# Graph network on one core: the final shift moved from the last stage into the feed-forward stages, and the last stage in a new order

## The chip, the cores and the metric

The kernel runs on one core of a Trainium2 chip. The metric is the device time of one execution in microseconds. A core has TensorE (PE, matrix products and transposes), VectorE (DVE), ScalarE (ACT), GpSimd (POOL), and SyncE (SP), which here only issues transfers. SBUF is the working memory of 128 partitions, PSUM the eight banks into which TensorE writes.

## The reference, cut to what matters

There are 10000 nodes of 512 features and 10000 edges. A first layer passes messages over the edges and adds its result to `x`; these rows, here called x1, are the residual of the second part. That part normalises x1, applies two attention layers with batch norms and feed-forward parts, a final layer norm, and adds:

```python
for l in range(L):                      # L = 2
    ...
    x = _batchnorm(x + attn, g1[l], beta1[l])
    ff = jax.nn.relu(x @ W1[l].T + b1[l]) @ W2[l].T + b2[l]
    x = _batchnorm(x + ff, g2[l], beta2[l])
return _layernorm(x, ln_g, ln_b)
...
x = x + _L1_gnn_ref(h, edge_index, ...)
```

So the output is x1 + layernorm(x) * ln_g + ln_b. The shift ln_b ("final shift") is one row of 512 numbers, added to all 10000 rows.

## The kernel before

The 10000 rows are 80 tiles of 125 rows (`PARTS`), 20 groups (`GROUPS`) of 4 tiles (`GROUP`). The features of all nodes lie transposed in SBUF as `xT` (128 partitions x 4 chunks x 10000 columns; `KC` = 4). The rows x1 lie in a scratch table in DRAM (`T.x1`); they are written early, in the stage that ends the first layer, and read in the last stage alone. The program is a sequence of stages; each is one or more blocks in which the engines run their own instruction lists and meet at the end. Within a block they are held together by semaphores that the code waits on and counts down by hand; no scheduler orders anything. In every block the order on an engine is the order of the code, and a wait holds all that stands behind it on that engine.

`norm_feed_forward` (line 2093) runs once in each of the two layers. Its first block makes the batch norm's scale and the scaled weights. Its second works through 20 groups, unrolled. TensorE makes the hidden values of group g+1 (line 2240), then the outputs of group g (lines 2252, 2253). ScalarE applies relu (2206) and rounds a copy (2212), GpSimd subtracts to get the low part (2227), which TensorE needs before the outputs. VectorE adds each output chunk to xT with scalar_tensor_tensor (2274) and takes batch-norm statistics (2281), four of each a group. SP and the DMA engines have nothing to do in this block.

`batchnorm` (2048) follows, a few small operations. After the second layer comes `finish` (2296), the last stage:

- SP loads gain and shift rows, each broadcast to 125 partitions (2318), waits for both, signals, and then loads x1 in groups of four tiles into two slots and stores them when both pairs of a slot are summed: store g, wait until it has landed, load g+2 into the same slot (2326, 2331). `rows_dma` (59 to 62) makes two transfers of each, one for 112 rows and one for 13, so a group's x1 is 1.02 MB in 896 + 104 KB.
- ScalarE makes `column`, the batch-normed xT of one pair of tiles, in 8 instructions of 128x125 (2394). It waits for `column_free`, which VectorE gives for the first time only after the gain row's signal. `norm` (2404) normalises a tile from PSUM into `z` with VectorE's and GpSimd's results.
- TensorE transposes the columns of a pair into two banks of `psZ` (2437); there are four banks.
- VectorE alternates `add` for a pair (2465: z times gain; 2472: x1 plus z) and `statistics` for a later pair (2452, 2457).
- GpSimd alternates `shifted` (2368: x1 plus shift, a pair of tiles) and `scales` (2352, 2353, 2356, 2360: from mean and variance to scale and offset).

Of the kernel before, what the change touches and what calls it, by code (L numbers as in the profile page):

```python
# [2092 lines left out]
def norm_feed_forward(chip, sb, ps, T, xT, gain, shift, w1, b1, w2, b2):  # L2093
# [96 lines left out]
    hid, parts_ = sb("hid", [2 * FF, 2, cols_n]), sb("hid_parts", [2 * FF, 2, cols_n], F32R)  # L2190

# [3 lines left out]
    with nc.Block() as block:  # L2195

# [23 lines left out]
        @block.gpsimd  # L2220
        def _(pool):
            pool.sem_inc(s["hid_free"], 2)
            for g in range(GROUPS):
# [72 lines left out]
def finish(chip, sb, ps, T, xT, gain, shift, out):  # L2296
# [3 lines left out]
    column = sb("column", [128, 2, 2, KC, PARTS])  # L2300
    gain_row, shift_row = sb("gain_row", [PARTS, D]), sb("shift_row", [PARTS, D])
# [3 lines left out]
    psZ = ps("psZ", 4, [128, D])  # L2305
    done, adone, pooled = chip.sem("dve_done"), chip.sem("act_done"), chip.sem("pool_done")
    names = ("column_ready", "column_free", "psZ_ready", "psZ_free", "var_ready", "normed", "z_ready", "z_free", "sum_ready")
# [5 lines left out]
    with nc.Block() as block:  # L2313

        @block.sync
        def _(sp):
            for o, i_ in ((gain_row, gain), (shift_row, shift)):
                sp.dma_start(o[:], i_.unsqueeze(0).to_broadcast([PARTS, D])).then_inc(chip.sem("bias_in"), 16)
            sp.wait_ge(chip.sem("bias_in"), 32)
            sp.sem_inc(chip.sem("bias_in"), -32)  # L2320
            sp.sem_inc(chip.sem("gains_here"), 1)
            sp.sem_inc(chip.sem("shifts_here"), 1)

            def load(g, b):
                sp.wait_ge(stored[b], ROWS_DMA)
                sp.sem_inc(stored[b], -ROWS_DMA)
                rows_dma(sp, x1[:, b], t_in[:, ds(g * GROUP, GROUP)], x_in[b])

            def store(g, b):
                sp.wait_ge(sum_done[b], 2)  # L2330
                sp.sem_inc(sum_done[b], -2)
                rows_dma(sp, t_out[:, ds(g * GROUP, GROUP)], x1[:, b], stored[b])

            for b in range(2):
                sp.sem_inc(stored[b], ROWS_DMA)
                load(b, b)
            with sp.Fori(0, GROUPS // 2 - 1) as i:
                for b in range(2):
                    store(i * 2 + b, b)
                    load(i * 2 + b + 2, b)  # L2340
            for b in range(2):
                store(GROUPS - 2 + b, b)
            for b in range(2):
                sp.wait_ge(stored[b], ROWS_DMA)
                sp.sem_inc(stored[b], -ROWS_DMA)

        @block.gpsimd
        def _(pool):
            def scales(u):
# [12 lines left out]
            pool.wait_ge(chip.sem("shifts_here"), 1)  # L2362
            pool.sem_inc(chip.sem("shifts_here"), -1)
            scales(0)
# [6 lines left out]
            with pool.Fori(0, GROUPS // 2 - 1):  # L2371
                for b in range(2):
                    pool.wait_ge(x_in[b], ROWS_DMA)
                    pool.sem_inc(x_in[b], -ROWS_DMA)
                    for u in range(2):
                        shifted(b, u)
                        scales(1 - u)
            for b in range(2):
                pool.wait_ge(x_in[b], ROWS_DMA)
                pool.sem_inc(x_in[b], -ROWS_DMA)  # L2380
                for u in range(2):
                    shifted(b, u)
                    if (b, u) != (1, 1):
                        scales(1 - u)

        @block.scalar
        def _(act):
            def columns(pair, u):
                act.wait_ge(s["column_free"], 1)
                act.sem_inc(s["column_free"], -1)  # L2390
                for k in range(2):
                    for c in range(KC):

                        column_op = nc.scalar.activation(column[:, u, k, c], xT[:, c, ds((pair * 2 + k) * PARTS, PARTS)],
                                                         ACT.Identity, bias=T.bn_off[:, c:c + 1], scale=T.bn_scale[:, c:c + 1])
                        column_op.then_inc(s["column_ready"], 1)

            def norm(u):
# [4 lines left out]
                for k in range(2):  # L2403
                    nc.scalar.activation(z[:, u, k], psZ[2 * u + k][0:PARTS], ACT.Identity, bias=off[:, u, k:k + 1],
# [5 lines left out]

            act.sem_inc(s["psZ_free"], 2)
            columns(0, 0)
            columns(1, 1)
            with act.Fori(0, PAIRS // 2 - 1) as i:
                for u in range(2):
                    norm(u)
                    columns(i * 2 + u + 2, u)
            norm(0)
            norm(1)
            act.wait_ge(s["psZ_free"], 2)  # L2420
            act.sem_inc(s["psZ_free"], -2)
# [6 lines left out]
        def _(pe):  # L2428
            with pe.Fori(0, PAIRS // 2):
                for u in range(2):  # L2430
                    pe.wait_ge(s["psZ_free"], 1)
                    pe.sem_inc(s["psZ_free"], -1)
                    for k in range(2):
                        pe.wait_ge(s["column_ready"], KC)
                        pe.sem_inc(s["column_ready"], -KC)  # L2435
                        for c in range(KC):
                            last = nc.tensor.transpose(psZ[2 * u + k][0:PARTS, c * 128:(c + 1) * 128], column[:, u, k, c],  # L2437
                                                       T.ident[:])
                        last.then_inc(s["psZ_ready"], 1)

        @block.vector
        def _(dve):
            dve.wait_ge(chip.sem("gains_here"), 1)
            dve.sem_inc(chip.sem("gains_here"), -1)
            dve.sem_inc(s["z_free"], 2)
            dve.sem_inc(s["column_free"], 2)

            def statistics(u):
                for k in range(2):
                    dve.wait_ge(s["psZ_ready"], 1)  # L2450
                    dve.sem_inc(s["psZ_ready"], -1)
                    nc.vector.bn_stats(out=stats[:, k], in_=psZ[2 * u + k][0:PARTS]).then_inc(done, 1)
                dve.sem_inc(s["column_free"], 1)
                dve.wait_ge(done, 2)
                dve.sem_inc(done, -2)
                for k in range(2):
                    nc.vector.bn_aggr(out=mv[:, u, k], in_=stats[:, k]).then_inc(done, 1)
                dve.wait_ge(done, 2)
# [3 lines left out]
            def add(b, u):  # L2462
# [4 lines left out]
                dve.wait_ge(s["sum_ready"], 1)  # L2467
                dve.sem_inc(s["sum_ready"], -1)
# [3 lines left out]
                nc.vector.tensor_tensor(rows, rows, z[:, u], ALU.add).then_inc(done, 1)  # L2472
                dve.wait_ge(done, 1)
# [3 lines left out]


            statistics(0)
            statistics(1)  # L2480
            with dve.Fori(0, GROUPS // 2 - 1):
                for b in range(2):
                    for u in range(2):
                        add(b, u)
                        statistics(u)
            for b in range(2):
                for u in range(2):
                    add(b, u)
                    if b == 0:
                        statistics(u)  # L2490
# [6 lines left out]
def program(nc, A, out, scratch):  # L2497
    ctx = ExitStack()
    with ctx:
# [61 lines left out]
        for layer in range(LAYERS):  # L2561
# [7 lines left out]
            with ExitStack() as norms:  # L2569
# [3 lines left out]
                with chip.stage() as stage:  # L2573
                    norm_feed_forward(chip, *allocator(stage), T, xT, A.g1[layer], A.beta1[layer], A.ff1[layer], A.ffb1[layer],
                                      A.ff2[layer], A.ffb2[layer])
                with chip.stage() as stage:
                    batchnorm(chip, allocator(stage)[0], T, A.g2[layer], A.beta2[layer])
        with chip.stage() as stage:
            finish(chip, *allocator(stage), T, xT, A.ln_g, A.ln_b, out)
# [40 lines left out]
```

## Time and profile before

| | us |
|---|---|
| median of 3 runs | 4343.14 (4335.89 to 4351.41) |
| the profiled execution | 4343.24 |
| its span, first to last instruction | 4341.1 |
| busy in it: PE / DVE / POOL / ACT | 3024.7 / 2077.4 / 1854.7 / 1449.1 |
| mean granted TensorE clock | 0.824 |

Times in the trace are microseconds from the start of the span. The two feed-forward stages lie at about 2552 to 2672 and 3948 to 4068, the last stage at 4074.9 to 4341.1. A row of the timeline has start, duration, engine, line, operation, output<-input, the count of merged instructions, and in brackets the idle time of the engine ahead of it with what ended it. "DVEq" is VectorE's sequencer, which handles waits and semaphores.

### The profile page before, as it was taken

How to read it: one execution, taken by the hardware profiler on the slowest of the kernel's cores; microseconds unless marked ns; L12 is line 12 of the kernel's file. 1: busy time of each engine (PE TensorE's matmuls, PEld its weight loads, DVE VectorE, ACT ScalarE, POOL GpSimd, SP SyncE). 2: the span in 40 equal slices, each digit the busy share in tenths (PEclk: the TensorE clock that was granted, in tenths of full speed). 3: DMA queues.
4: the chain of work that ended last, by engine and by line, in shares of the span. 5: the costliest groups of instructions: out<-in, count | busy, mean ns of one | idle time of the engine just before them, and what ended most of it. 6: DMA issues, size and time to landing. Idle time of an engine off the chain costs nothing. (4 is left out here: it accounts for less than half of the span.)

```text
span 4341.1 us, 60196 instructions
## 1 busy us (share of the span) xinstructions
PE 3024.7 (70%) x13010; PEld 2349.5 (54%) x13010; DVE 2077.4 (48%) x3630; ACT 1449.1 (33%) x2237; POOL 1854.7 (43%) x1565
## 2 busy tenths in 40 slices
PE   4963222646759989788499467999978849947533
PEld 3951111545547767566388344777755638734332
DVE  2532212645542212355566577432245556567766
ACT  2542220006753334233133012333323313301476
POOL 1336645461110034577388011004467738701498
PEclk9995555557779999899799678999989979967755
DMA  5754442026742222577244420232257724451255
GB/s 174 214 167 80 94 105 33 1 35 190 213 141 85 92 87 91 145 222 214 82 131 131 136 71 20 92 99 79 92 165 209 218 72 131 121 153 46 62 163 158
DMA packets 318018, 522.40 MB, mean 120 GB/s; under 512 B 164437, under 2 KB 176090, under 8 KB 300187
## 3 DMA queue, kind: packets, MB, share of 16 engines
q1 hardware_dynamic: 131888, 355.87, 27.2%
q0 software_dynamic: 186048, 165.69, 16.1%
q14 instruction: 61, 0.49, 0.0%
q8 instruction: 21, 0.34, 0.0%
HBM read 273.35 MB, written 262.22 MB: 123 GB/s over the span
## 5 line engine op out<-in xcount | busy, mean ns | idle before, releaser
L1624 PE MATMUL psP<-w_high,x_high 128*125 128x512 f32 x1920 | 777.0, 405 | 205.8 <-PEq L1620 204.9
L1624 PE MATMUL psP<-w_high,x_low 128*125 128x512 f32 x1920 | 764.8, 398 | 0.0
L1624 PE MATMUL psP<-w_low,x_high 128*125 128x512 f32 x1920 | 763.2, 397 | 0.0
L1576 DVE TENSOR_TENSOR x_low<-xT,x_high 128x1000 fp32r<-128x1000 f32 (+1 forms) x320 | 300.5, 940 | 735.7 <-DVEq L1574 735.7
L1534 ACT ACTIVATE row<-psP 125x512 f32<-125x512 f32 x480 | 287.8, 599 | 806.9 <-ACTq L1533 806.9
L1624 PEld LDWEIGHTS psP<-w_high,x_high 128*125 128x125 f32 x1920 | 360.0, 187 | 350.6 <-issue 265.9
L1568 POOL TENSOR_TENSOR row<-row,bias_row 125x512 f32<-125x512 f32 x160 | 206.9, 1293 | 783.9 <-POOLq L1567 783.9
L1624 PEld LDWEIGHTS psP<-w_high,x_low 128*125 128x125 f32 x1920 | 359.8, 187 | 93.0
L1624 PEld LDWEIGHTS psP<-w_low,x_high 128*125 128x125 f32 x1920 | 360.7, 188 | 85.1
L1524 ACT ACTIVATE x_high<-xT 128x1000 fp32r (+3 forms) x320 | 266.0, 833 | 165.2 <-ACTq L1519 137.8
L570 PE MATMUL psR<-edge,same 125*125 125x256 f32 x160 | 74.4, 645 | 306.3 <-PEq L568 306.3
L1816 POOL DMA_INDIRECT v_rows<-v,src_i x160 | 211.9, 1325 | 173.2 <-issue 163.2
L1948 PE MATMUL psY<-wo_high,a_high 128*125 128x512 f32 x640 | 266.6, 417 | 0.1
L1659 POOL DMA_INDIRECT q_rows<-q,dst_ext x160 | 215.1, 1344 | 120.2 <-issue 88.6
L1948 PE MATMUL psY<-wo_high,a_low 128*125 128x512 f32 x640 | 253.7, 396 | 0.0
L1948 PE MATMUL psY<-wo_low,a_high 128*125 128x512 f32 x640 | 252.7, 395 | 0.0
L1824 POOL DMA_INDIRECT agg<-y_rows,row_i x160 | 208.3, 1302 | 69.6 <-issue 47.2
L1659 POOL DMA_INDIRECT k_rows<-k,src_i x160 | 214.0, 1337 | 49.0 <-issue 45.9
L2016 PE MATMUL psT_x<-ident,attn_rows 125*128 125x125 f32 x640 | 129.1, 387 | 150.1 <-PEq L2014 133.3
L737 POOL DMA_INDIRECT agg_l<-summed,scatter_i x80 | 162.7, 2034 | 145.0 <-DMA agg_l<-summed,scatter_i 86.0
L570 PEld LDWEIGHTS psR<-edge,same 125*125 125x125 f32 x160 | 49.7, 326 | 321.9 <-issue 310.6
L2437 PE MATMUL psZ<-ident,column 128*125 128x128 f32 x320 | 95.0, 451 | 167.1 <-PEq L2435 167.1
(287 smaller groups left out, 5714.7 us busy)
## 6 DMA issues: line engine op xcount, KB each, us to landing
k<-row SPq DMA_DIRECT2D x160, 224.0 KB
q<-row SPq DMA_DIRECT2D x160, 224.0 KB
v<-row SPq DMA_DIRECT2D x160, 224.0 KB
attn_rows<-agg SPq DMA_DIRECT2D x40, 896.0 KB
agg_l<-xT SPq DMA_DIRECT2D x40, 448.0 KB
agg<-xT SPq DMA_DIRECT2D x20, 896.0 KB
xin_d<-in_x SPq DMA_DIRECT2D x40, 448.0 KB
x_rows<-xin_d SPq DMA_DIRECT2D x20, 896.0 KB
```

Source lines behind the costliest of these rows:

```text
L570: last = nc.tensor.matmul(psR[2 * b + j // 2][0:PARTS, j % 2], same[:, b, j], edge[:, b, j].rearrange("p a f -> p (a f)"), start=True, sto ...
L737: nc.gpsimd.indirect_dma_start(out=T.agg_l0[j % 2][:, :], out_offset=bass.IndirectOffsetOnAxis(ap=scatter_i[:, b, j:j + 1], axis=0), in_=s ...
L1524: nc.scalar.activation(x_high[:, b], xs, ACT.Copy).then_inc(s["high_done"], 1)
L1534: nc.scalar.activation(row[:, b], psP[n][0:PARTS], ACT.Copy).then_inc(adone, 1)
L1568: nc.gpsimd.tensor_tensor(row[:, b], row[:, b], bias_row[:], ALU.add).then_inc(row_ready[b], 1)
L1576: nc.vector.tensor_tensor(x_low[:, b], xs, x_high[:, b], ALU.subtract).then_inc(s["split_ready"], 1)
L1624: last = nc.tensor.matmul(psP[k % 4][0:PARTS], x[:, b, c, j * PARTS:(j + 1) * PARTS], w[:, c], start=n == 0, stop=n == len(parts) - 1)
L1659: nc.gpsimd.indirect_dma_start(out=rows[:, b], out_offset=None, in_=table[:, :], in_offset=bass.IndirectOffsetOnAxis(ap=index, axis=0), bo ...
L1816: nc.gpsimd.indirect_dma_start(out=v[:, n], out_offset=None, in_=T.v[:, :], in_offset=bass.IndirectOffsetOnAxis(ap=T.src_i[:, t:t + 1], ax ...
L1824: nc.gpsimd.indirect_dma_start(out=T.agg[:, :], out_offset=bass.IndirectOffsetOnAxis(ap=T.row_i[:, t:t + 1], axis=0), in_=y[:, n], in_offs ...
L1948: last = nc.tensor.matmul(psY[b][0:PARTS], a[:, b, c], w[:, c], start=k == 0, stop=k == len(parts) - 1)
L2016: last = nc.tensor.transpose(psT[b][c][:, j * PARTS:(j + 1) * PARTS], rows[:, b, j, c * 128:(c + 1) * 128], T.ident[0:PARTS, 0:PARTS])
```

## The change

The shift addition leaves the last stage. In each feed-forward stage GpSimd now does it for 20 of the 40 pairs of tiles, one after each of its subtractions; SP loads a pair of x1 tiles from the table, and stores it back there, over three slots. In the last stage GpSimd keeps the power and the product, and VectorE takes over the two tiny operations ahead of them. ScalarE makes the columns of a whole group in 4 instructions of 128x500; the PSUM banks are eight in place of four; VectorE's order is taken apart so that each step is statistics of a later pair, scaling, aggregates, addition, moments. The gain row's transfer is issued first and waited for after the first two loads, and VectorE waits for it only ahead of its first scaling.

```diff
 def norm_feed_forward(..., final_shift, first_pair):
+    x1, shift_row = sb("x1_rows", [PARTS, 3, 2, D]), sb("shift_row", [PARTS, D])
...
+        @block.sync
+        def _(sp):
+            def load(u):
+                sp.wait_ge(x1_out[u % 3], ROWS_DMA)
+                sp.sem_inc(x1_out[u % 3], -ROWS_DMA)
+                rows_dma(sp, x1[:, u % 3], x1_pair(u), x1_in[u % 3])
+            def store(u):
+                sp.wait_ge(x1_shifted[u % 3], 1)
+                sp.sem_inc(x1_shifted[u % 3], -1)
+                rows_dma(sp, x1_pair(u), x1[:, u % 3], x1_out[u % 3])
+            sp.dma_start(shift_row[:], final_shift.unsqueeze(0).to_broadcast([PARTS, D])).then_inc(chip.sem("shift_in"), 16)
+            for n in range(3):
+                sp.sem_inc(x1_out[n], ROWS_DMA)
+            load(0)
+            load(1)
+            for u in range(GROUPS):
+                if u + 2 < GROUPS:
+                    load(u + 2)
+                store(u)
...
         @block.gpsimd
         def _(pool):
+            def shifted(u):
+                pool.wait_ge(x1_in[u % 3], ROWS_DMA)
+                pool.sem_inc(x1_in[u % 3], -ROWS_DMA)
+                rows = x1[:, u % 3]
+                nc.gpsimd.tensor_tensor(rows, rows, shift_row[:].unsqueeze(1).to_broadcast([PARTS, 2, D]), ALU.add)\
+                    .then_inc(pooled, 1)
+                pool.wait_ge(pooled, 1)
+                pool.sem_inc(pooled, -1)
+                pool.sem_inc(x1_shifted[u % 3], 1)
+            pool.wait_ge(chip.sem("shift_in"), 16)
...
                 pool.sem_inc(s["hid_low_ready"], 1)
                 pool.sem_inc(s["hid_free"], 1)
+                shifted(g)
...
 def finish(...):
-    column = sb("column", [128, 2, 2, KC, PARTS])
+    column = sb("column", [128, 2, KC, GROUP * PARTS])
-    psZ = ps("psZ", 4, [128, D])
+    psZ = ps("psZ", 8, [128, D])
...
             def scales(u):
-                nc.gpsimd.tensor_scalar(rstd[:, u], mv[:, u, :, 1], LN_EPS, None, ALU.add).then_inc(pooled, 1)
-                nc.gpsimd.tensor_scalar(off[:, u], mv[:, u, :, 0], -1.0, None, ALU.mult).then_inc(pooled, 1)
-                pool.wait_ge(pooled, 2)
-                pool.sem_inc(pooled, -2)
...
-            def shifted(b, u):
-                rows = x1[:, b, 2 * u:2 * u + 2]
-                nc.gpsimd.tensor_tensor(rows, rows, shift_row[:].unsqueeze(1).to_broadcast([PARTS, 2, D]), ALU.add)\
-                    .then_inc(s["sum_ready"], 1)
...
+            def columns(g, b, chunks):
+                for c in chunks:
+                    nc.scalar.activation(column[:, b, c], xT[:, c, ds(g * (GROUP * PARTS), GROUP * PARTS)], ACT.Identity,
+                                         bias=T.bn_off[:, c:c + 1], scale=T.bn_scale[:, c:c + 1]).then_inc(s["column_ready"], 1)
...
+            act.sem_inc(s["psZ_free"], 4)
+            columns(0, 0, range(KC))
+            columns(1, 1, range(KC))
+            with act.Fori(0, GROUPS // 2 - 1) as i:
+                for b in range(2):
+                    norm(b, 0)
+                    act.wait_ge(s["column_free"], 1)
+                    act.sem_inc(s["column_free"], -1)
+                    columns(i * 2 + b + 2, b, (0, 1))
+                    norm(b, 1)
+                    columns(i * 2 + b + 2, b, (2, 3))
...
+            def moments(u):
+                dve.wait_ge(done, 2)
+                dve.sem_inc(done, -2)
+                nc.vector.tensor_scalar(rstd[:, u], mv[:, u, :, 1], LN_EPS, None, ALU.add).then_inc(done, 1)
+                nc.vector.tensor_scalar(off[:, u], mv[:, u, :, 0], -1.0, None, ALU.mult).then_inc(done, 1)
...
+            def step(b, u):
+                statistics(1 - b, u)
+                scaled(u)
+                aggregates(u)
+                added(b, u)
+                moments(u)
+                added_done(b, u)
+                moments_done()
```

## Rows read from the trace of the kernel before

**Rows 1.** Windows: stretch, length, busy us (and instructions) by engine, granted clock, DMA share, GB/s.

```profile
4074.90:4341.10 266.20, 94.98 (x320) 73.54 (x320) 165.56 (x240) 184.43 (x400) 223.32 (x200) 0.50 0.54 156
...
3970.00:4050.00 80.00, 80.00 (x250) 47.04 (x249) 77.44 (x125) 20.77 (x32) 19.20 (x16) 1.00 0.00 1
```

**Rows 2.** Timeline of one pair in the last stage, VectorE and GpSimd.

```profile
4203.47 1.22 DVE L2465 TENSOR_TENSOR z<-z,gain_row 125x1024 f32<-125x1024 f32 x1 [0.35 <-DVEq L2464]
4203.67 1.11 POOL L2352 TENSOR_SCALAR rstd_z<-mv_z 125x2 f32<-125x2 f32 x1
4204.84 1.23 DVE L2472 TENSOR_TENSOR x<-x,z 125x1024 f32<-125x1024 f32 x1
4204.86 1.29 POOL L2353 TENSOR_SCALAR off_z<-mv_z 125x2 f32<-125x2 f32 x1
...
4206.33 0.71 POOL L2356 TENSOR_TENSOR rstd_z<-rstd_z,minus_half 125x2 f32<-125x2 f32 x1 [0.18 <-POOLq L2355]
...
4207.22 0.20 POOL L2360 TENSOR_TENSOR off_z<-off_z,rstd_z 125x2 f32<-125x2 f32 x1 [0.18 <-POOLq L2359]
```

**Rows 3.** One line: instructions, min/median/max ns, first and last start, GpSimd's shift addition.

```profile
L2368 POOL TENSOR_TENSOR x<-x,shift_row x40: 2342/2346/2356, 4089.3 to 4330.7; 125x1024 f32<-125x1024 f32 x40
```

**Rows 4.** Timeline of the start of the last stage.

```profile
4074.90 0.28 SPq L2318 DMA_DIRECT2D gain_row<-in_ln_g  x1
...
4081.37 6.22 ACT L2394 ACTIVATE column<-xT,bn_off,bn_scale 128x125 f32<-128x125 f32 x16 [22.03 <-ACTq L2390]
...
4084.48 0.70 DVE L2452 BATCH_NORM_STATS2 stats_z<-psZ 125x6 f32<-125x512 f32 x1 [13.24 <-DVEq L2451]
...
4087.46 0.24 POOL L2352 TENSOR_SCALAR rstd_z<-mv_z 125x2 f32<-125x2 f32 x1 [12.94 <-POOLq L2351]
```

**Rows 5.** Timeline of the end of the last stage.

```profile
4334.32 1.23 DVE L2472 TENSOR_TENSOR x<-x,z 125x1024 f32<-125x1024 f32 x1
```

**Rows 6.** Groups of instructions by line and form: count, busy us, mean ns; one by line.

```profile
L2452 DVE BATCH_NORM_STATS2 stats_z<-psZ 125x6 f32<-125x512 f32 x65 | 45.4, 699 | 40.3 <-DVEq L2451 40.3
...
L2457 DVE BATCH_NORM_AGGREGATE mv_z<-stats_z 125x2 f32<-125x6 f32 x64 | 7.9, 165 | 4.7
...
L2171 DVE TENSOR_SCALAR bn_scale<-bn_mv x2: 170/170/170, 2551.0 to 3947.4; 128x4 f32<-128x4 f32 x2
...
L1265 ACT ACTIVATE h_d<-xin_d,shift_d,rstd_d 125x512 f32<-125x512 f32 x80 | 62.4, 804 | 3.8 <-ACTq L1262 3.8
L2404 ACT ACTIVATE z<-psZ,off_z,rstd_z 125x512 f32<-125x512 f32 x80 | 57.9, 774 | 47.2 <-ACTq L2402 47.2
```

**Rows 7.** Single lines of both feed-forward stages, min/median/max ns.

```profile
L2227 POOL TENSOR_TENSOR hid_parts<-hid,hid_parts x40: 1238/1244/1252, 2566.4 to 4059.5; 64x500 fp32r<-64x500 f32 x40
...
L2274 DVE SCALAR_TENSOR_TENSOR xT<-xT,bn_scale,psY_f x160: 710/720/736, 2568.9 to 4066.3; 128x500 f32<-128x500 f32 x160
...
L2281 DVE BATCH_NORM_STATS2 bn_stats<-xT x160: 655/672/682, 2570.2 to 4067.5; 128x6 f32<-128x500 f32 x160
```

**Rows 8.** Timeline inside and at the end of the second feed-forward stage.

```profile
4008.10 1.24 POOL L2227 TENSOR_TENSOR hid_parts<-hid,hid_parts 64x500 fp32r<-64x500 f32 x1 [4.21 <-POOLq L2226]
...
4010.54 0.78 PE L2252 MATMUL psY_f<-hid_parts,w_high 128*128 128x500 f32 x1
...
4012.98 1.25 POOL L2227 TENSOR_TENSOR hid_parts<-hid,hid_parts 64x500 fp32r<-64x500 f32 x1 [3.64 <-POOLq L2226]
...
4059.51 1.24 POOL L2227 TENSOR_TENSOR hid_parts<-hid,hid_parts 64x500 fp32r<-64x500 f32 x1 [3.93 <-POOLq L2226]
...
4066.89 1.25 DVE L2281 BATCH_NORM_STATS2 bn_stats<-xT 128x6 f32<-128x500 f32 x2
```

**Rows 9.** SP's issues in the last stage, and a window in which a store moves.

```profile
4200.33 0.34 SPq L61 DMA_DIRECT2D out<-x  x1
...
4205.59 0.34 SPq L61 DMA_DIRECT2D x<-x_rows  x1
...
4201.00:4204.00 3.00, 0.88 (x4) 0.58 (x3) 1.68 (x5) 2.03 (x4) 2.83 (x3) 0.50 0.97 314
```

More of the change, by code:

```diff
@@ L2195, in norm_feed_forward @@
     with nc.Block() as block:
+        @block.sync
[17 more added lines that the diff above has]
+                store(u)
+            for n in range(3):
+                sp.wait_ge(x1_out[n], ROWS_DMA)
+                sp.sem_inc(x1_out[n], -ROWS_DMA)
         @block.scalar
@@ L2409, in norm @@
                 act.sem_inc(s["z_ready"], 1)
[L2411 to L2421, printed above, removed]
+            act.sem_inc(s["psZ_free"], 4)
[9 more added lines that the diff above has]
+                    columns(i * 2 + b + 2, b, (2, 3))
+            for b in range(2):
+                norm(b, 0)
+                norm(b, 1)
+            act.wait_ge(s["psZ_free"], 4)
+            act.sem_inc(s["psZ_free"], -4)
             act.wait_ge(s["column_free"], 2)
@@ L2428, in _, with statistics @@
         def _(pe):
[L2429 to L2439, printed above, removed]
+            with pe.Fori(0, GROUPS // 2):
+                for b in range(2):
+                    pe.wait_ge(s["column_ready"], KC)
+                    pe.sem_inc(s["column_ready"], -KC)
+                    for u in range(2):
+                        pe.wait_ge(s["psZ_free"], 1)
+                        pe.sem_inc(s["psZ_free"], -1)
+                        for k in range(2):
+                            j = 2 * u + k
+                            for c in range(KC):
+                                last = nc.tensor.transpose(psZ[4 * b + j][0:PARTS, c * 128:(c + 1) * 128],
+                                                           column[:, b, c, j * PARTS:(j + 1) * PARTS], T.ident[:])
+                            last.then_inc(s["psZ_ready"], 1)
         @block.vector
         def _(dve):
-            dve.wait_ge(chip.sem("gains_here"), 1)
-            dve.sem_inc(chip.sem("gains_here"), -1)
             dve.sem_inc(s["z_free"], 2)
-            dve.sem_inc(s["column_free"], 2)
-            def statistics(u):
+            def statistics(b, u):
                 for k in range(2):
@@ L2451, in statistics, with aggregates @@
                     dve.sem_inc(s["psZ_ready"], -1)
-                    nc.vector.bn_stats(out=stats[:, k], in_=psZ[2 * u + k][0:PARTS]).then_inc(done, 1)
-                dve.sem_inc(s["column_free"], 1)
+                    nc.vector.bn_stats(out=stats[:, k], in_=psZ[4 * b + 2 * u + k][0:PARTS]).then_inc(done, 1)
+                if u == 1:
+                    dve.sem_inc(s["column_free"], 1)
+            def aggregates(u):
                 dve.wait_ge(done, 2)
@@ L2476, in add @@
                 dve.sem_inc(s["z_free"], 1)
-            statistics(0)
-            statistics(1)
+            def step(b, u):
[6 more added lines that the diff above has]
+                moments_done()
+            for u in range(2):
+                statistics(0, u)
+                aggregates(u)
+                moments(u)
+                moments_done()
+            dve.wait_ge(chip.sem("gains_here"), 1)
+            dve.sem_inc(chip.sem("gains_here"), -1)
             with dve.Fori(0, GROUPS // 2 - 1):
@@ L2483, in _ @@
                     for u in range(2):
[L2484 to L2490, printed above, removed]
+                        step(b, u)
+            for u in range(2):
+                step(0, u)
+            for u in range(2):
+                scaled(u)
+                added(1, u)
+                added_done(1, u)
 class Names:
@@ L2578, in program @@
         with chip.stage() as stage:
-            finish(chip, *allocator(stage), T, xT, A.ln_g, A.ln_b, out)
+            finish(chip, *allocator(stage), T, xT, A.ln_g, out)
 def kernel(**inputs):
```

65 lines of the change are left out of this document (25 added, 40 removed).

## Prediction

> **What bounds the kernel now.** I read the busy time by stage first, then the last stage instruction by instruction, then the feed-forward stage in the same way.
>
> In the last stage (the first window of [rows 1]) no engine but GpSimd is near full: 223 us busy of 266, VectorE 166, ScalarE 184, the DMA engines 54%. The stage works through 40 pairs of tiles. The shift addition comes once a pair and has its first and last start in [rows 3]: (4330.7 - 4089.3) / 39 = **6.19 us a pair**. The timeline [rows 2] shows what GpSimd does in that time: variance plus epsilon, minus the mean, the power, the product, and then the shift addition of 2.35 us [rows 3]. The reader should look at the two tiny operations on 125x2 numbers. They take 1.11 and 1.29 us here, but 0.24 us where VectorE is idle (4087.46, [rows 4]). Each of the long ones begins while VectorE runs a TENSOR_TENSOR with both inputs in SBUF (4203.47 and 4204.84), and ends as that ends. So a pair costs GpSimd 1.11 + 1.29 + 0.18 + 0.71 + 0.18 + 0.20 + 2.35 = 6.0 us and some 0.15 of queue: it is the bound, and part of it is waiting for VectorE.
>
> In the feed-forward stage (the second window of [rows 1]) TensorE is busy 80.0 of 80 us at full clock, VectorE 77.4, GpSimd only 19.2. VectorE runs 8 instructions a group of four tiles, 125 in 80 us: a group lasts 80 / (125 / 8) = 5.12 us. There are two such stages of 20 groups.
>
> **The last stage after the change.** The price of the step (one pair) by engine:
>
> GpSimd keeps the power and the product: 0.71 + 0.18 + 0.20 and about 0.2 of queue = 1.3 us [rows 2]. It is out of the bound. Removed are 2.35 and the two tiny operations.
>
> ScalarE makes the columns of four tiles with 4 instructions of 128x500 in place of 16 of 128x125. No row has that form; below it stands the 128x125 form itself, 6.22 / 16 = 0.39 us a piece [rows 4], above it 0.80, the same function with scale and shift from SBUF on 125x512 [rows 6]. I take 0.80, the nearer in size. A pair costs 2 x 0.80 + 2 x 0.774 [rows 6] = 3.15 us. TensorE's transposes cost 94.98 / 40 = 2.4 us a pair [rows 1] at the granted clock of 0.50, the lower level. Both are beside VectorE.
>
> VectorE becomes the bound. It keeps two bn_stats (0.70 each), two aggregates (0.165 each) and two TENSOR_TENSOR (1.224 each by [rows 2]), and gets two tiny tensor_scalar; 0.17 each by the 128x4 row [rows 6]. Sum of durations: 1.40 + 0.33 + 2.45 + 0.34 = 4.52 us. To this come the waits on VectorE's own results. Where nothing else is late one shows 0.15 us (4203.47 + 1.22 to 4204.84) or 0.35 with several queue operations (the mark on 4203.47) [rows 2]. Now each such wait stands in a row. The new order puts a foreign operation between every producer and consumer (statistics, scaling, aggregates, addition, moments), so only the one at the end of the step stays open, 0.35 to 0.5. Against it goes what back-to-back instructions overlap: in the feed-forward stage 125 instructions whose mean is (0.720 + 0.672) / 2 = 0.696 [rows 7] occupy 77.44 us and not 87, so 0.08 each, up to 5 times a step. 4.52 + 0.45 - 0.35 = 4.62; I take **T = 4.6 us**. The ends: 4.3 (all overlap, a short last gap), 5.0 (no overlap, and 0.5 of gap).
>
> The Trainium skill (VectorE: DVE Perf Modes, The DRAIN you can't avoid) says that the next instruction waits for the pipeline to empty in any case and that a semaphore between two costs nothing more; then T would be the bare 4.52 and the reordering by itself would be worth nothing. The rows above show both an overlap without waits and a gap with them, so the trace does not agree, though the two nearly cancel here.
>
> Is that pace fed? Statistics of group g+2 come two steps after the scaling of group g. Its norm on ScalarE can start 1.6 us into the step before that scaling; columns and transposes are through about 1.5 us ahead of the statistics that want them. With eight banks no bank has to be freed inside that loop: the norm frees a pair's banks before the columns that refill them are made. The scaled values are there some 2.9 us early. So ScalarE, TensorE and GpSimd hide.
>
> The start. The first SP instruction is at 4074.90, yet ScalarE's first column starts at 4081.37 [rows 4]: it waited for a signal that VectorE gives only after both broadcast rows have landed. After the change neither VectorE's first statistics nor ScalarE wait for it. ScalarE begins at about 4075.0; four columns end at 4078.2; so the first statistics stand at 4079.7 (before: 3.1 us from first column to first statistics, with 4 x 0.39 = 1.6 of columns in it, so 1.5 behind them) and the two prologue pairs end at 4085.4. Group 1's columns (until 4081.4) and transposes (4084.4) are ready for that. The residual rows, asked for from 4075.3 on, are there too. Then 38 full steps: 38 x 4.6 = 174.8, and two last pairs with scaling and addition alone, 2 x 2.9 = 5.8. VectorE's last addition ends at 4085.4 + 174.8 + 5.8 = 4266.0, where it ended at 4334.32 + 1.23 = 4335.55 [rows 5]. The store behind it is unchanged. **Gain 69.6 us**, 6 of them from the start.
>
> **The feed-forward stages.** Added per group: one GpSimd addition (2.35 us), one load and one store of two tiles (0.5 MB each), four issues on SP, which had nothing to do here. GpSimd's present operation ends at 4008.10 + 1.24 = 4009.34, the next starts at 4012.98 [rows 8]: 3.6 us are free and 2.35 + about 0.4 fit. TensorE needs the operand at 4010.54, so there is another 1.2 us of slack. If the cover goes (rows that arrive late), GpSimd's subtraction behind it is delayed, then TensorE's second matmuls, then VectorE. The DMA is idle in this stage: 1.02 MB per 5.12 us is 200 GB/s, against 314 at a share of 0.97 [rows 9]. The three slots allow 3 x 5.12 - 2.75 = 12.6 us for a store and the load behind it; a full one of twice the size takes 5.3 from its issue to the next load's issue [rows 9], so some 8 for both. At the end the last addition would be done at 4059.51 + 1.24 + 2.75 = 4063.5, its store (half the transfer of a full one, some 3.8 us) landed by about 4067.3, as VectorE ends at 4066.89 + 1.25 = 4068.1 [rows 8]. At the start the broadcast row and the first load run while TensorE makes the first hidden tile, ahead of GpSimd's first turn. I take zero for both stages, and bound it by 0 and +20 us (0.5 us a group); a gain is excluded, nothing is removed there.
>
> **Sum.** Profiled execution 4343.24 us, span 4341.1; its median over three runs is 4343.14, the same for this purpose. 4343.2 - 69.6 = 4273.6: **4274**. A measurement of this kernel can tell about 0.3%, 13 us.
>
> **Rivals.**
> (a) The transfers bound the last stage. A slot's store and reload are in sequence: 5.3 us, then about 5.9, so D = 11.2. The slot must be back within three steps less 1.5 us: 3T - 1.5 = 12.3. It fits by 1.1 us. If stores and loads of the two slots hinder each other (each takes 30% longer, D = 14.3), then T = (14.3 + 1.5) / 3 = 5.3 and the time is 4274 + 38 x 0.7 = 4300. For it: little slack. Against: the DMA engines would be busy some 6.6 of 9.2 us a group, and the two hardly overlap. Chance 0.14.
> (b) Residual rows arrive late in the feed-forward stages, 0.5 us a group: 4294. Chance 0.08.
> (c) Slower than before. GpSimd's new addition reads SBUF while VectorE runs scalar_tensor_tensor. If the two excluded each other as in [rows 2], VectorE, busy 97% there, would lose up to 2.35 us a group, 40 x 2.3 = 92: 4366. It decides from 69.6 / 40 = 1.7 us a group. Against it: GpSimd's present operation of that stage always meets VectorE and lasts 1238 to 1252 ns, and VectorE's keep to 710 to 736 and 655 to 682 [rows 7]; in the last stage a meeting made them swing by over 1 us. Chance 0.04. The Trainium skill (SBUF, Who interferes with whom) has the rule that VectorE collides with a GpSimd read only with two SBUF inputs or in a two-port mode; here the second tensor is in PSUM, and the trace agrees.
> (d) The change takes work off GpSimd but the pair stays at 6.2 us, by a loop through ScalarE, TensorE and VectorE that I took as hidden; only the 6 us of the start remain: 4337. ScalarE's 3.15 us a pair speak against it. Chance 0.04.
>
> **The numbers.** The forecast as worked out has 0.70; with T between 4.3 and 5.0 it spans 4262 to 4289. The range takes in (a) and (b): 4260 to 4308. Faster 0.70 + 0.14 + 0.08 = 0.92; within 0.3% is (d), 0.04; slower is (c), 0.04.
>
> **What the new profile would show.** Last stage: VectorE near full, additions 4.6 us apart; GpSimd's power at 0.71 us inside the next statistics; columns near 0.80 us; first column by 4075.5; 5.3 us from a store's issue to the issue of the load behind it. Feed-forward: TensorE full, GpSimd's subtraction at 1.24 us and the shift at 2.35, VectorE's durations unchanged, first-to-last as before. The prediction is wrong if VectorE's additions wait for loaded rows (a), if the feed-forward stages lengthen (b, c), or if VectorE idles for TensorE or ScalarE in the last stage (d).

## The result and the profile after

The changed kernel takes 4271.35 us, median of 4 runs (4265.50 to 4276.68), the kernel before 4345.70 (4 runs); the ratio is 0.9832, 95% interval 0.9812 to 0.9852. The forecast was 4274. The profiled execution took 4276.68, 66.6 less than before's own 4343.24; its span is 4274.9.

I compare by stage, since one execution's times outside the changed stages move by some us: the stretch ahead of the first feed-forward stage, which is the same code, was 6.7 us longer in the profile after (VectorE's first aggregate at 2555.17 and not 2548.44). A feed-forward stage is counted from VectorE's first aggregate in it (line 2168) to the first of the batch norm behind it (2084), the last stage from SP's first issue to the end of VectorE's last addition.

| stage | before | after |
|---|---|---|
| first feed-forward | 123.82 | 123.99 |
| second feed-forward | 123.65 | 125.64 |
| last | 260.65 | 191.62 |

The timeline of the last stage, one step of VectorE and what GpSimd and ScalarE do beside it (the rows answer to [rows 2]):

```profile
4184.01 0.70 POOL L2393 TENSOR_TENSOR rstd_z<-rstd_z,minus_half 125x2 f32<-125x2 f32 x1 [4.09 <-POOLq L2392]
4184.03 1.29 DVE L2468 BATCH_NORM_STATS2 stats_z<-psZ 125x6 f32<-125x512 f32 x2 [0.50 <-DVEq L2467]
...
4184.89 0.20 POOL L2397 TENSOR_TENSOR off_z<-off_z,rstd_z 125x2 f32<-125x2 f32 x1 [0.18 <-POOLq L2396]
4185.25 1.21 DVE L2492 TENSOR_TENSOR z<-z,gain_row 125x1024 f32<-125x1024 f32 x1
...
4186.37 0.24 DVE L2476 BATCH_NORM_AGGREGATE mv_z<-stats_z 125x2 f32<-125x6 f32 x2
4186.60 1.23 DVE L2502 TENSOR_TENSOR x<-x,z 125x1024 f32<-125x1024 f32 x1
...
4187.74 0.16 DVE L2481 TENSOR_SCALAR rstd_z<-mv_z 125x2 f32<-125x2 f32 x1
4187.81 0.16 DVE L2482 TENSOR_SCALAR off_z<-mv_z 125x2 f32<-125x2 f32 x1
...
4188.47 1.30 DVE L2468 BATCH_NORM_STATS2 stats_z<-psZ 125x6 f32<-125x512 f32 x2 [0.50 <-DVEq L2467]
```

VectorE's five kinds of work follow each other with overlap and no gap; one gap of 0.50 us is left where the step ends. A step without other waits, from one statistics to the next, is 4188.47 - 4184.03 = **4.44 us**. The power and the product fit inside the statistics. The mean from the first addition (4090.23) to the last of a full step is (4260.28 - 4090.23) / 37 = **4.60 us**. These lines of the timeline show where the rest is, and the last two pairs:

```profile
4182.16 1.23 DVE L2502 TENSOR_TENSOR x<-x,z 125x1024 f32<-125x1024 f32 x1 [0.31 <-DVEq L2500]
...
4197.93 1.30 DVE L2468 BATCH_NORM_STATS2 stats_z<-psZ 125x6 f32<-125x512 f32 x2 [0.89 <-DVEq L2467]
...
4260.28 1.23 DVE L2502 TENSOR_TENSOR x<-x,z 125x1024 f32<-125x1024 f32 x1
...
4262.16 1.25 DVE L2492 TENSOR_TENSOR z<-z,gain_row 125x1024 f32<-125x1024 f32 x1 [0.50 <-DVEq L2491]
4265.09 1.23 DVE L2502 TENSOR_TENSOR x<-x,z 125x1024 f32<-125x1024 f32 x1 [1.69 <-DVEq L2500]
```

At the turn of the loop, every fourth step, the gap is 0.89 in place of 0.50; and the wait at 2500 is mostly the one for the x1 rows: 4.2 us in 9 places, 1.7 of it in the place at 4265.09, behind the last full step. In two of the nine places it is under 0.2 us. The window of the stage has VectorE busy 158.46 of 191.7 us and the DMA engines at 0.72, where [rows 1] had 0.54:

```profile
4077.70:4269.40 191.70, 71.15 (x320) 66.80 (x320) 158.46 (x320) 117.34 (x160) 35.86 (x80) 0.62 0.72 210
```

The second feed-forward stage, GpSimd alone, at its middle and near its end (compare [rows 8]):

```profile
3998.54 1.24 POOL L2270 TENSOR_TENSOR hid_parts<-hid,hid_parts 64x500 fp32r<-64x500 f32 x1 [1.13 <-POOLq L2269]
4000.21 2.38 POOL L2257 TENSOR_TENSOR x_rows<-x_rows,shift_row 125x1024 f32<-125x1024 f32 x1 [0.43 <-POOLq L2255]
...
4051.45 1.24 POOL L2270 TENSOR_TENSOR hid_parts<-hid,hid_parts 64x500 fp32r<-64x500 f32 x1 [0.35 <-POOLq L2269]
4054.24 2.38 POOL L2257 TENSOR_TENSOR x_rows<-x_rows,shift_row 125x1024 f32<-125x1024 f32 x1 [1.56 <-POOLq L2255]
4056.98 1.24 POOL L2270 TENSOR_TENSOR hid_parts<-hid,hid_parts 64x500 fp32r<-64x500 f32 x1 [0.35 <-POOLq L2269]
```

At 3998 GpSimd still waits 1.13 us for work. At 4054 it waits 1.56 us for rows (line 2255 waits for x1_in) and then takes the next subtraction at once: it has become late, and a group takes 4056.98 - 4051.45 = 5.53 us. SP's own list shows why:

```profile
4055.25 0.32 SPq L61 DMA_DIRECT2D x_rows<-x_rows  x1
4055.61 0.40 SPq L62 DMA_DIRECT2D x_rows<-x_rows  x1
4056.13 0.33 SPq L61 DMA_DIRECT2D x_rows<-x_rows  x1
4056.50 0.40 SPq L62 DMA_DIRECT2D x_rows<-x_rows  x1
4060.60 0.32 SPq L61 DMA_DIRECT2D x_rows<-x_rows  x1
```

The first two are a load, the next two the store behind it, the last one the next load, which waits until that store has landed: 0.88 us of issues and 4.47 of store, 5.35 a group. The stores form a chain of their own that is longer than the 5.17 us that a group takes at the middle of the stage. Another half microsecond comes at the stage's end, as the block ends only when its last store has landed: VectorE is idle for 0.92 us ahead of the batch norm's first aggregate, where it was idle for 0.43 before, and the last store had been issued at 4067.83, only 2.7 us before VectorE's last statistics ended. With the store issued 4.3 us before that end (run store_first below) the idle time is 0.43 again.

### The profile page after: what moved, and what is told of

The parts are those of the page before. It is cut to its first block and busy times, and to the rows that moved or that the text cites. A ratio compares the mean times of both kernels' runs of the same rounds, so it can differ in the third digit from the quotient of the medians.

```text
span 4274.9 us, 59926 instructions
## 1 busy us (share of the span) xinstructions
PE 3037.6 (71%) x13010; PEld 2366.9 (55%) x13010; DVE 2071.2 (48%) x3710; ACT 1382.6 (32%) x1997; POOL 1759.4 (41%) x1485
## 5 line engine op out<-in xcount | busy, mean ns | idle before, releaser
L2016 PEld LDWEIGHTS psT_x<-ident,attn_rows 125*128 125x128 f32 x640 | 119.5, 213 | 161.2 <-issue 161.2
```

The source lines that it names most:

```text
L2016: last = nc.tensor.transpose(psT[b][c][:, j * PARTS:(j + 1) * PARTS], rows[:, b, j, c * 128:(c + 1) * 128], T.ident[0:PARTS, 0:PARTS])
```

## The experiments

Stage times in us, each from the one profiled execution of its kernel; ratios are against the kernel before on the same chip, with 95% interval.

| run | median | ratio | first / second feed-forward | last stage |
|---|---|---|---|---|
| the change | 4271.35 | 0.9832 (0.9812 to 0.9852) | 123.99 / 125.64 | 191.62 |
| ff_only | 4337.67 | 0.9987 (0.9978 to 0.9997) | 122.96 / 123.88 | 248.99 |
| ff_moments | 4314.65 | 0.9942 (0.9925 to 0.9958) | 124.77 / 125.38 | 234.32 |
| finish_only | 4268.73 | 0.9830 (0.9813 to 0.9846) | 122.47 / 122.71 | 188.69 |
| cols125 | 4290.71 | 0.9879 (0.9862 to 0.9895) | 125.27 / 124.03 | 205.69 |
| dve_order | 4307.21 | 0.9929 (0.9913 to 0.9946) | 122.98 / 122.47 | 229.22 |
| pool_small | 4268.32 | 0.9826 (0.9805 to 0.9848) | 124.12 / 126.25 | 187.48 |
| banks4 | 4275.39 | 0.9844 (0.9825 to 0.9863) | 123.76 / 123.57 | 191.31 |
| late_start | 4275.26 | 0.9849 (0.9832 to 0.9865) | 123.61 / 123.77 | 193.57 |
| store_first | 4269.39 | 0.9823 (0.9808 to 0.9838) | 123.82 / 123.74 | 190.45 |
| ff_twice | 4338.82 (one run) | | 160.28 / 160.22 | 189.84 |
| combo | 4270.68 | 0.9828 (0.9815 to 0.9842) | 122.92 / 123.72 | 187.17 |
| halves | 4271.03 | 0.9819 (0.9806 to 0.9833) | 122.63 / 124.02 | 186.69 |

The table also shows how far a stage time differs between executions of the same code. The last stage of the change is, unaltered, that of finish_only, store_first and ff_twice: 188.69 to 191.62. Its feed-forward code is that of seven other runs (ff_only, ff_moments, cols125, dve_order, pool_small, banks4, late_start): 122.96 to 125.27 in the first stage, 122.47 to 126.25 in the second. A difference inside these spreads shows nothing by itself. In the last stage the waits for x1 rows are what differs most, so small effects are read below from the stage time less these waits; for the change that is 191.6 - 4.2 = 187.4, for finish_only, store_first and ff_twice 187.4, 187.3 and 187.8.

**The shift moved, and nothing else.**

```diff
 # last stage of before, GpSimd
-                nc.gpsimd.tensor_tensor(rows, rows, shift_row[:]..., ALU.add).then_inc(s["sum_ready"], 1)
+                pool.sem_inc(s["sum_ready"], 1)
```

> The feed-forward part of the change alone: the shift is added there, and the last stage is that of before with GpSimd's shift addition taken out of it (the signal it gave stays). I read the last stage from SP's first instruction to the end of VectorE's last addition: 260.7 us before, 191.6 after. Theory (the shift addition was the bound of the last stage, but the rest of the change is needed for most of the gain): GpSimd falls from 6.0 to some 3.5 us a pair, and the old ScalarE list (3.17 of columns, 1.45 of norm, 0.5 and 0.2 of waits) and the old VectorE order (4.2 busy and four open gaps) hold the pair at about 5.4 us: stage about 230, time about 4318. Rival (GpSimd's shift was all that mattered): about 4.6 us a pair, stage under 205, time near 4285.

Both were wrong: of the 69 us only 11.7 came in the profiled last stage, and the timings of the whole kernel show 4.7 us (interval 1 to 10). A pair took 5.9 us, by turns 6.26 and 5.54. The timeline of one of the longer:

```profile
4206.77 0.25 DVE L2499 BATCH_NORM_AGGREGATE mv_z<-stats_z 125x2 f32<-125x6 f32 x2
4207.37 1.31 POOL L2396 TENSOR_SCALAR rstd_z<-mv_z 125x2 f32<-125x2 f32 x1 [4.95 <-POOLq L2395]
4207.37 1.23 DVE L2507 TENSOR_TENSOR z<-z,gain_row 125x1024 f32<-125x1024 f32 x1 [0.35 <-DVEq L2506]
4208.75 1.22 DVE L2514 TENSOR_TENSOR x<-x,z 125x1024 f32<-125x1024 f32 x1
4208.76 1.29 POOL L2397 TENSOR_SCALAR off_z<-mv_z 125x2 f32<-125x2 f32 x1
4210.23 0.71 POOL L2400 TENSOR_TENSOR rstd_z<-rstd_z,minus_half 125x2 f32<-125x2 f32 x1 [0.18 <-POOLq L2399]
...
4211.53 1.45 ACT L2446 ACTIVATE z<-psZ,off_z,rstd_z 125x512 f32<-125x512 f32 x2 [2.04 <-ACTq L2444]
```

GpSimd had sat idle for 4.95 us, so it no longer is the bound; but ScalarE now waits 2.04 us for it, because GpSimd's two tiny operations start exactly as VectorE's two long ones do, and outlast them. (In every other pair they meet no such operation and take 0.23 us each.) A loop of columns, transposes, statistics, GpSimd and norm had taken the bound's place, with the collision of [rows 2] inside it.

**The two tiny operations taken out of that loop.** To ff_only:

```diff
-                nc.gpsimd.tensor_scalar(rstd[:, u], ...)   # and off, with the wait for both
+                nc.vector.tensor_scalar(rstd[:, u], ...)   # and off, behind the aggregates
```

> The kernel of the run ff_only with one more thing: the two tiny operations go to VectorE, right behind the aggregates, in the old order. In ff_only the stage fell from 260.7 to 249.0 us alone; in its trace every second pair goes round a loop of ScalarE's columns, TensorE, VectorE's statistics, GpSimd's four operations and ScalarE's norm, and there the two tiny operations last 1.31 and 1.29 us under VectorE's TENSOR_TENSOR in place of 0.23 each. Theory (that loop, with the collision in it, is the bound that took GpSimd's place): without the two in it, and with 0.5 more on VectorE, two pairs take 12.2 - 2.1 + 0.5 = 10.6, so the stage falls to 249 - 20 x 1.6 = 217 us. Rival (another bound holds, ScalarE's 16 columns or VectorE's gaps): over 235.

234.3: 14.7 us came, where the theory had 32. The number lies 17 us over the theory's 217 and less than 1 under the rival's edge of 235. The loop was broken, and the rival's other bound, VectorE's gaps, took over:

```profile
4184.06 1.29 DVE L2490 BATCH_NORM_STATS2 stats_z<-psZ 125x6 f32<-125x512 f32 x2 [0.44 <-DVEq L2489]
...
4189.55 1.29 DVE L2490 BATCH_NORM_STATS2 stats_z<-psZ 125x6 f32<-125x512 f32 x2 [0.44 <-DVEq L2489]
```

A pair takes 5.49 us between the turns of the loop. It is the same in dve_order below, which has the same order on VectorE.

**VectorE's order undone** (dve_order):

```diff
             def step(b, u):
-                statistics(1 - b, u)
                 scaled(u)
-                aggregates(u)
                 added(b, u)
-                moments(u)
                 added_done(b, u)
+                statistics(1 - b, u)
+                aggregates(u)
+                moments(u)
                 moments_done()
```

> The change with one part undone: VectorE's order within a step is that of before (scaling, addition, statistics, aggregates, moments), each operation right behind the one whose result it needs. Theory: every wait on an own result opens a gap of 0.15 to 0.5 us, four more a step than in the new order, so 5.2 to 5.5 us a pair and a last stage of 191.6 + 38 x 0.8 = 222 us. Rival, the rule by which a semaphore between two instructions costs nothing: the order is worth nothing, the stage stays under 195.

As the theory had it, though 229.2 is 7 us over its 222. A step without other waits is 5.49 us in place of 4.44, so the order is worth 1.05 us a pair. The trace has the gaps one by one:

```profile
4182.81 1.29 DVE L2468 BATCH_NORM_STATS2 stats_z<-psZ 125x6 f32<-125x512 f32 x2 [0.44 <-DVEq L2467]
...
4184.25 0.25 DVE L2476 BATCH_NORM_AGGREGATE mv_z<-stats_z 125x2 f32<-125x6 f32 x2
4184.65 0.17 DVE L2481 TENSOR_SCALAR rstd_z<-mv_z 125x2 f32<-125x2 f32 x1
...
4185.24 1.25 DVE L2492 TENSOR_TENSOR z<-z,gain_row 125x1024 f32<-125x1024 f32 x1 [0.35 <-DVEq L2491]
...
4186.64 1.23 DVE L2502 TENSOR_TENSOR x<-x,z 125x1024 f32<-125x1024 f32 x1
```

0.15 ahead of the aggregates, 0.15 ahead of the moments, 0.35 ahead of the scaling, 0.15 ahead of the addition, 0.44 behind it: 1.24 us where the change has 0.50, and some 0.08 of overlap lost at four of them. In this kernel a wait on VectorE's own result does cost, and of the parts undone here the order gives the most. The Trainium skill (VectorE: DVE Perf Modes, The DRAIN you can't avoid) says that a semaphore between chained operations costs nothing extra; the trace does not agree. The same section says that a next operation which is not held starts earlier, and the overlap in the order of the change agrees with that; the prediction had taken the rule without this exception.

**ScalarE's columns undone** (cols125): four instructions of 128x125 in place of each of 128x500.

> The change with one part undone: ScalarE makes the columns with 16 instructions of 128x125 a group again. Theory: ScalarE becomes the bound, 3.17 + 1.45 + about 0.8 of waits = 5.4 us a pair in place of 4.56, so the last stage takes 191.6 + 38 x 0.85 = 224 us. Rival (ScalarE was hidden either way, the columns of four tiles are worth nothing by themselves): 192.

205.7, between the two: 14.1 us. ScalarE did become the bound:

```profile
4183.17 3.17 ACT L2408 ACTIVATE column<-xT,bn_off,bn_scale 128x125 f32 x8 [0.44 <-ACTq L2433]
4186.24 1.43 ACT L2419 ACTIVATE z<-psZ,off_z,rstd_z 125x512 f32<-125x512 f32 x2
4188.01 3.17 ACT L2408 ACTIVATE column<-xT,bn_off,bn_scale 128x125 f32 x8 [0.34 <-ACTq L2422]
```

But the wait that I had added to it (0.8) was twice too large, so a pair is 4.9 and not 5.4 us. Of the 14.1 us, 4.4 come before the first addition, which stands 16.89 us behind SP's first issue and not 12.48.

**The two tiny operations given back to GpSimd**, in the new order (pool_small):

> The change with one part undone: the two tiny operations (variance plus epsilon, minus the mean) are GpSimd's again; their signal goes out once the aggregates are done, so while VectorE's addition runs. Theory: the first of them waits for the addition's end (about 1.2 us), the power and the product then end 1.8 us behind it, which meets VectorE's next scaling by some tenths, but with two pairs of lead nobody waits: VectorE's step loses its two tiny operations, 4.56 to about 4.3 to 4.5 us, stage 182 to 190 (191.6 with the change). Rival (the collision costs as much here as before the change, so moving them was what mattered): stage over 200.

187.5, 4.1 us less than the change:

```profile
4180.62 1.30 DVE L2472 BATCH_NORM_STATS2 stats_z<-psZ 125x6 f32<-125x512 f32 x2 [0.44 <-DVEq L2471]
...
4183.55 0.95 POOL L2393 TENSOR_SCALAR rstd_z<-mv_z 125x2 f32<-125x2 f32 x1 [1.72 <-POOLq L2392]
...
4184.86 1.29 DVE L2472 BATCH_NORM_STATS2 stats_z<-psZ 125x6 f32<-125x512 f32 x2 [0.44 <-DVEq L2471]
```

The first of them does last 0.95 us under VectorE's addition, and nobody waits for it. Without the two VectorE's bare step is 4.24 us and not 4.44, 7.6 us over 38 steps; about half of that goes into longer waits for x1 rows, 8.0 us in place of 4.2. So this part of the change costs VectorE 0.20 us a step, while in the old order (ff_moments) it had paid 14.7 us.

**Four banks** (banks4: `psZ` with 4 banks, the bank index 2u + k, two pairs free at the start):

> The change with one part undone: four PSUM banks in place of eight, the columns of four tiles stay. Then a pair's transposes wait for the norm of the same pair of the group before, and its statistics come two steps behind the last: 4.44 + 0.1 + 1.1 (GpSimd) + 1.45 to 2.9 (norm, behind columns at times) + 1.3 to 2.5 (transposes) = 8.4 to 10.9 us for two steps that take 8.9 now. Theory: near the edge, 4.6 to 5.2 us a pair, stage 193 to 216. Rival (banks are worth nothing): 191.6 within 1.

191.3, the rival by its number, but only because VectorE waits 1.5 us for x1 rows and not 4.2. Less these waits the stage is 189.8 against 187.4, so the banks are worth some 2.4 us: the first full step's statistics wait 1.71 us in place of 0.54, and one step in four takes 4.56 us in place of 4.44. Elsewhere the statistics wait 0.50 as before.

**The start undone** (late_start: SP waits for the gain row ahead of its loads, ScalarE for the signal):

> The change with one part undone: SP waits for the gain row before it loads x1, and ScalarE waits for that signal ahead of its first column. Theory: the row lands some 4.5 us after the first SP instruction, so ScalarE's first column moves from 0.1 to about 4.7 us behind it and the stage grows by that, to about 196.3; the first x1 rows still come in time. Rival (the first residual rows, now later, hold the first additions): over 199.

ScalarE's first column moved from 0.10 to 4.07 us behind SP's first issue, the first addition from 12.48 to 16.45, but the stage only grew by 1.95. VectorE's waits at the line of the x1 rows sum to 2.0 us here and to 4.2 in the change; less these waits the stage grew by 191.6 - 187.4 = 4.2 us, as much as its start moved. The early start is worth 4 us, near the theory's 4.7, and the waits for rows hid half of it.

**The last stage alone** (finish_only). The shift is added nowhere, which is work left out.

> The new last stage alone; the shift isn't added anywhere, which is work left out, so the feed-forward stages are those of before. From VectorE's first aggregate of the second feed-forward stage to its first in the stage behind it before took 123.65 us, after 125.64. Theory: the last stage stays at 191.6 within 1 us, the two feed-forward stages come back to 123.8 and 123.7, and the time is 2 us under that of the change. Rival (the additions cost the feed-forward stages more than their spans show, by the clock or by the stages around them): over 6 us under it.

The feed-forward stages came back, to 122.5 and 122.7. The last stage took 2.9 us less than with the change, which the theory did not say, and all of it is waits for x1 rows: 1.3 us in place of 4.2. A store takes 5.11 to 5.13 us here until the next load's issue, in the change 5.11 to 5.60.

**The store ahead of the load** (store_first):

```diff
             for u in range(GROUPS):
+                store(u)
                 if u + 2 < GROUPS:
                     load(u + 2)
-                store(u)
```

> The change with SP's order in the feed-forward stages turned: store u, then load u+2, in place of load u+2, then store u. In the change SP issues a load only when the store of the pair before has landed and the next store behind that, so stores follow each other at 0.9 us of issues plus 4.5 us of landing = 5.4 to 5.5 us, over the 5.17 us of a group; in its second stage GpSimd came to wait up to 1.7 us for rows and the stage took 125.6 us against 123.65. Theory (this chain on SP is what lengthens the feed-forward stages): with the store ahead of the load no store waits for the one before; both stages take 122.5 to 124.0, GpSimd's wait for rows stays at 0.43 throughout; time 1 to 3 us lower, which is less than a timing can show. Rival (the transfers themselves are too slow there, load and store at once): still over 125 in one of them.

123.8 and 123.7, GpSimd's wait for rows is 0.43 us at 36 of the 40 additions, 1.39 at one, and 19.1 us in all (31.6 with the change). By themselves the two stage times show little, as ff_only with the old chain has a second stage of 123.88. The waits show more. Of the eight runs with the old chain, the three whose second stage took 125.4 to 126.3 us have 17 to 20 us of these waits in it, the five with 122.5 to 124.0 have 9.3 to 11.4; with the store first they are 9.5. So the chain on SP lengthens the stage where it bites, and it does not always bite: at 5.35 to 5.5 us a round against 5.17 it eats up three slots of slack only by the stage's end, or not at all.

**The addition made twice** (ff_twice, which adds the shift two times):

> The change with GpSimd's shift addition in the feed-forward stages made twice, which changes the result (the shift is added two times). It asks how much cover is left. Theory: GpSimd needs 1.24 + 0.43 + 2.38 + 0.2 + 2.38 + 0.35 = 7.0 us a group where TensorE needs 5.17, so it becomes the bound: each stage grows by 20 x 1.8 = 36 us to about 160, the kernel by 70; VectorE's scalar_tensor_tensor stays at 0.73 us and its statistics at 0.67, though GpSimd now reads SBUF at nearly all times. Rival (the two exclude each other, only hidden so far): VectorE's durations grow by tenths.

160.3 and 160.2, as the theory had it. VectorE's lines in these stages (instructions, min/median/max ns) can be held against [rows 7]:

```profile
L2322 DVE SCALAR_TENSOR_TENSOR xT<-xT,bn_scale,psY_f x160: 712/724/739, 2567.8 to 4131.2; 128x500 f32<-128x500 f32 x160
...
L2329 DVE BATCH_NORM_STATS2 bn_stats<-xT x160: 657/673/681, 2569.1 to 4132.4; 128x6 f32<-128x500 f32 x160
```

724 and 673 ns against 720 and 672: with GpSimd reading SBUF nearly all the time VectorE's instructions with one SBUF tensor do not slow. This agrees with the rule of the Trainium skill named under rival (c) (SBUF, Who interferes with whom).

**A version from the parts** (combo): pool_small, store_first, and VectorE's loop over six groups. Then **halves**: combo with each slot stored in two pieces.

> A version built from the runs: the change with the two tiny operations back on GpSimd (pool_small), the store ahead of the load (store_first), and VectorE's loop in the last stage over six groups in place of two, because every fourth step of the change showed an idle time of 0.89 us in place of 0.50 at the loop's turn. Theory: 4 us from the first, 2 from the second, 6 turns x 0.4 = 2.4 from the third: stage 185, feed-forward 123 each, time about 4263. Rival (the pace of 4.2 us a step runs into the x1 transfers, and each gain turns into a wait for rows): stage over 187.

> The version combo with the last stage's stores in two halves, each as its pair is summed, so that the last piece to land is half as large and starts as before. In pool_small VectorE waited 6.1 us in 15 places for x1 rows. Theory (store and reload of a slot in sequence are what those waits are): the slot is back about 1.5 us earlier, the waits go to under 1 us, stage 4 to 5 us under that of combo. Rival (the half takes nearly as long as the whole, as in the feed-forward stages, and SP issues twice as much): no gain, or some us lost.

Combo's stage is 187.2, no better than pool_small: the rival. Its waits of VectorE in the last stage:

```profile
DVE stats_z L2472 <- DVEq L2471: 26.2, 40, 8.3
DVE x L2503 <- DVEq L2501: 9.9, 16, 1.6
```

The wait for x1 rows (2501) has grown to 9.9 us, and SP's list shows the loop:

```profile
4171.69 0.34 SPq L61 DMA_DIRECT2D out<-x  x1
...
4177.41 0.34 SPq L61 DMA_DIRECT2D x<-x_rows  x1
...
4180.84 0.34 SPq L61 DMA_DIRECT2D out<-x  x1
```

A slot's store takes 5.7 us to the next load's issue, and the rows of that load released VectorE at 4184.38 after 0.91 us of wait: D = 12.7. The other slot's store starts in between (4180.84), and from there to 4184.4 the DMA engines' busy share is 1.00. Halving the stores left 9.5 us of waits and 186.7. Neither version can be told from the change by its time.

## Why the prediction was right

The last stage was forecast to give 69.6 us and gave 260.65 - 191.62 = 69.0. That they agree so closely is in part offsets between terms.

- **GpSimd as the bound**, with the collision in [rows 2]: right as a reading of before. But taking the shift away alone gives 11.7 us, since the same collision holds the next loop. The forecast didn't need that number, as it costed all parts together.
- **T = 4.6**: measured 4.60, but by offset: the bare step is 4.44 and not 4.62, and two things that I had not counted filled the rest, the loop's turn (0.39 every fourth step, 0.10 a step) and the waits for rows (2.4 us in 37 steps, 0.06). The term mis-sized is the sum of durations less the overlap, 4.52 - 0.35 = 4.17 forecast and 4.44 - 0.50 = 3.94 measured; the gap at the end was 0.50, the top of the 0.35 to 0.5 forecast.
- **ScalarE's column** of 128x500: 0.79 against 0.80.
- **The start**: VectorE's first addition stands 12.48 us behind SP's first issue, before 17.96, so 5.5 of the 6 us. Undoing SP's and ScalarE's part of it cost 4 us once the waits for rows are taken off.
- **The ends**: the first full step began 4087.67 - 4077.75 = 9.9 us behind SP's first issue, forecast 10.5. The two last pairs took 7.2 us, forecast 5.8: VectorE waits 1.69 us there, mostly for the last group's rows, which the forecast had not counted.
- **The banks** were taken to keep a wait out of the loop; with four the loop holds too, and they are worth 2.4 us.
- **The tiny operations** on VectorE were priced as part of T, rightly; that they would be better left where they were, I did not see.
- **Feed-forward at zero**: this step failed in part. The measured cost was 0.2 and 2.0 us in this execution, and -1.2 to +2.6 in the second stage of the other runs with the same code. I had allowed a store and the load behind it three group lengths; the runs showed that SP's order makes each store wait for the one before, so 5.35 us had to fit into one group length.
- **Rival (a)** was the nearest: in the change the rows are late in 7 places by 0.2 us or more, and in combo, at 4.49 us a pair, they are the bound. (b) came in small: rows were late in the feed-forward stages, at 2 us in all and not 20. (c) is refuted by ff_twice, (d) by the last stage's time.

Left open: why a store's time, and with it the waits for rows, differs between executions of the same last stage; where 7 of the 11.7 us of ff_only went in the whole kernel's time; and a third x1 slot in the last stage, which was not tried. The largest open question is whether the move itself is needed. No run leaves the shift addition on GpSimd in the new last stage. By the durations of before, power, product, queue and addition would sum to 1.3 + 2.35 = 3.65 us a pair (an estimate from [rows 2] and [rows 3]), less than VectorE's 4.44, unless the addition and VectorE's long operations hold each other up as in [rows 2]. So how much of the 69 us is owed to the move and how much to the new order and columns alone is not shown.

## What to carry to other kernels

Removing the work of the engine that is the bound gives only what the next loop lets through: here 12 of 69 us (in the stage's own time). Find that loop by following one item through all engines before counting. Between a producer and its consumer on one engine put an instruction that needs neither; and when an engine that issues transfers waits for one to land, see what stands behind that wait, for it turns a ring of slots into a chain.

## What had not been expected of the hardware

A store of half the size, with a load issued just ahead of it, took about 4.5 us from its first issue to the next load's issue (4.2 to 5.7), one of full size in the last stage 5.1 to 5.8 in the change and in combo. A loop's turn on VectorE cost 0.39 us (0.89 in place of 0.50). In the second feed-forward stage of the change TensorE waited 3.3 us for GpSimd ahead of its last outputs; from 4064 to 4067 the granted clock then was 0.52, near the lower of its two levels, and a matmul took 0.62 us and not 0.39. Before the change it had waited 1.7 us there, and the clock stayed at 1.00 from 4061 to 4064.
